# A three-stage transformer chain on one core: separate attention loops and the work between them, against one loop in which each batch's in-between work rides on the other batch's tiles

### What does this kernel compute?

```python
x = x + attn_a(layernorm(x))      # local attention: 16 heads of 8, window 128, mixed by a sigmoid gate
                                  # with a 64-token latent attention (4 heads of 8)
x = x + ffn(layernorm(x))         # ffn(x): x += attn(rmsnorm(x)) (causal, 16 heads of 8);
                                  #         x += silu(rmsnorm(x) @ up.T) @ down.T * (sum of the top-2 gate weights of 8)
x = x + attn_b(layernorm(x))      # 16 heads of 64, softmax over a 64 x 64 channel matrix per head
x = x + ffn(layernorm(x))
```

### What was edited?

The host program is rewritten around one list of steps: 6 stretches of 4 groups (local batch 0, local batch 1, then causal 0, 1, 0, 1), fully unrolled, where before there were three loops of 8 groups. The work between two loops of one batch (`pe_first`, `pe_latent`, `pe_after_a`, `pe_after_f`, `pe_channel`, `pe_before_loop`) is a Python generator; TensorE issues a piece of it ahead of a score tile of the other batch, and a yielded number says how many score tiles go by before the next piece. The work of a stretch starts at the second step of its first group after six tiles; what is left of it when the next batch's first max tile comes up (0.3 of the way through the stretch's last group) is issued at once (`beside.finish()`). Max tiles are placed by columns over the whole of the group before, where they stood in its first steps.

```diff
+    for g in groups:
+        p = g.plan
+        begin, end = (-1.0 + (BOUND_AT if g.hg == 0 else SOON_AT)), LATE_AT
+        for e in p.ring:
+            at = g.n + begin + (end - begin) * done / p.max_columns
...
+SOON_AT, BOUND_AT, LATE_AT, TURN_AT = 0.08, 0.3, 0.1, 0.05
...
-            pe_core(pe, sa, PLAN_A, lambda k: pe_early_heads(pe, sa, PLAN_A, "a", k))
-            pe_late_heads(pe, "a")
...
-            pe_ffn(pe, 0)
-            pe_attn_b(pe)
-            pe_ffn(pe, 1)
+            windows = [lambda: pe_in_first_loop(pe), lambda: pe_after_a(pe, 0, CE), lambda: pe_after_a(pe, 1, 2 * CE),
+                       lambda: pe_middle(pe, 0, 3 * CE), lambda: pe_middle(pe, 1, 4 * CE),
+                       lambda: pe_after_f(pe, 1, 0, 5 * CE)]
...
+                    up_to(ahead.n + cols / ahead.plan.columns)
+                    if ahead.hg == 0 and ka == 1 and m == 0:
+                        beside.work = windows.pop(0)()
+                        beside.left = 6
+                    beside.turn()
+                    if m == ST_RING:
+                        pe_values(pe, i, evacuated)
+                        evacuated += g.plan.steps[k][5]
+                    pe_score_tile(pe, ahead, ka, m)
...
+            beside.finish()
+            in_order(pe_after_f(pe, 1, 1, 6 * CE))
```

```diff
+        D_RING = Ring(mx, sem("max_bank_full"), sem("max_bank_empty"))
+        A_RING = Ring(st, sem("score_bank_full"), sem("score_bank_empty"))
```

```diff
-                    if mask is not None:
-                        mm = nc.tensor.matmul(bank[:, at:at + mask[1]], idb[:, :],
+            if mask is not None:
+                part = bank[:, 0:len(heads) * nq].rearrange("p (h q) -> p h q", h=len(heads))
+                mm = nc.tensor.matmul(part[:, :, 0:mask[1]], idb[:, :],
+                                      mask_t[:, None, mask[0]:mask[0] + mask[1]].broadcast_to([P, len(heads), mask[1]]),
...
-                    mm = nc.tensor.matmul(pv[j * VW:(j + 1) * VW, at:at + nq], VST[par][:, j, kb, :],
-                                          PR[:, half + j, 0:nq], start=new, stop=last, skip_group_check=True)
+                mm = nc.tensor.matmul(pv[j * VW:j * VW + HD + 1, at:at + nq], VALL[:, g.heads.start + j, kb, :],
+                                      PR[:, half + j, 0:nq], start=new, stop=last, skip_group_check=True)
```

More of the change, by code:

```diff
@@ L35 @@
 G = 4
[L36 removed]
+HG = H // G
 VW = 32
 PARTS = 3
[L39 to L41 removed]
+KROWS = PARTS * PARTS * HD
+ROWS = KROWS + 2
 KBLK = 5
@@ L52, with __init__ @@
 MAX_RING, ST_RING = 2, 3
+HQ = TPB // 2
+STORES = (PARTS + KBLK) * 16
+LOADS = 2 * PARTS * 16
 class Plan:
-    pass
+    def __init__(self, local):
+        self.local = local
+        self.steps = []
+        for c in range(CPB):
+            mine = []
+            for kb in range(TPB):
+                lo = kb * P
+                hi = min(lo + 2 * P, S) if local else S
+                q0, q1 = max(lo, c * CH), min(hi, (c + 1) * CH)
+                if q0 < q1:
+                    mask = (q0 - lo, q1 - q0) if local else (0, P) if q0 == lo else None
+                    mine.append((c, kb, q0, q1 - q0, mask))
+            for n, m in enumerate(mine):
+                self.steps.append((m[0], m[1], m[2], m[3], n == 0, n == len(mine) - 1, m[4]))
+        self.tiles = []
+        for s in self.steps:
+            per = 1 if s[3] > 256 else 2 if s[3] > P else 4
+            self.tiles.append([tuple(range(j, j + per)) for j in range(0, G, per)])
+        self.maxes = []
+        for qb in range(TPB):
+            k0 = max(0, (qb - 1) * P) if local else 0
+            nk = (qb + 1) * P - k0
+            per = 1 if nk > 512 else 2 if nk > 256 else 4
+            for j in range(0, G, per):
+                self.maxes.append((qb, tuple(range(j, j + per)), k0, nk))
+        self.second = min(n for n, m in enumerate(self.maxes) if m[0] >= HQ)
+        self.ring = list(range(len(self.maxes)))
+        self.ring.insert(self.second + MAX_RING, "a")
+        self.chunk = sum(s[0] == 0 for s in self.steps)
+        self.k_half = max(k for k, s in enumerate(self.steps) if s[0] == 0 or s[1] < HQ)
+        self.columns = sum(s[3] for s in self.steps) * G
+        self.max_columns = sum(m[3] * len(m[1]) for m in self.maxes)
@@ L59 @@
 class Sems:
     pass
[L63 to L143, removed]
@@ L146, in span, with __init__, fill, take @@
-def span(at, n):
-    return slice(at, at + n) if isinstance(at, int) else bass.ds(at, n)
+class Ring:
+    def __init__(self, banks, full, empty):
+        self.banks, self.full, self.empty = banks, full, empty
+        self.filled = self.taken = 0
+        self.at = {}
+        self.names = []
+        self.turns = []
+        self.marks = {}
+        self.due = []
+        self.made = set()
+    def fill(self, pe, name, turn="side"):
+        n = self.filled
+        self.filled += 1
+        self.at.setdefault(name, []).append(n + 1)
+        self.names.append(name)
+        self.turns.append(turn)
+        if n >= len(self.banks):
+            pe.wait_ge(self.empty, n - len(self.banks) + 1)
+        return self.banks[n % len(self.banks)]
+    def take(self, eng, name):
+        assert self.names[self.taken] == name, (self.names[self.taken], name)
+        self.taken += 1
+        eng.wait_ge(self.full, self.taken)
+        return self.banks[(self.taken - 1) % len(self.banks)]
+    def wait_drained(self, eng, name, n=-1):
+        eng.wait_ge(self.empty, self.at[name][n])
+    def wait_filled(self, eng, name, n=-1):
+        eng.wait_ge(self.full, self.at[name][n])
+    def mark(self, name):
+        self.marks[name] = self.filled
+    def need(self, name):
+        self.due.append((self.filled, name))
@@ new lines, in in_turn, with held @@
+def in_turn(ring, core, side):
+    work = {"core": core, "side": side}
+    rest = {"core": next(core, None), "side": next(side, None)}
+    due = list(ring.due)
+    def held(n):
+        return isinstance(rest["side"], str) and ring.marks[rest["side"]] > n
+    for n, turn in enumerate(ring.turns):
+        if turn == "core" and rest["side"] and not isinstance(rest["side"], str):
+            rest["side"] -= 1
+            if not rest["side"]:
+                rest["side"] = next(side, None)
+        while isinstance(rest["side"], str) and not held(n):
+            rest["side"] = next(side, None)
+        while due and due[0][0] <= n:
+            name = due.pop(0)[1]
+            while name not in ring.made:
+                assert rest["side"] and not held(n), (name, n, rest["side"], ring.names[n])
+                rest["side"] = next(side, None)
+        while rest[turn]:
+            assert not held(n), (rest["side"], n)
+            rest[turn] = next(work[turn], None)
+        rest[turn] = next(work[turn], None)
+    while rest["side"] is not None:
+        rest["side"] = next(side, None)
+    assert rest["core"] is None
@@ new lines, in in_order, with __init__, schedule @@
+def in_order(work):
+    for _ in work:
+        pass
+class Group:
+    def __init__(self, n, stage, b, hg, plan):
+        self.n, self.stage, self.b, self.hg, self.plan = n, stage, b, hg, plan
+        self.par = n % 2
+        self.at = (b * HG + hg) * S
+        self.heads = slice(b * H + hg * G, b * H + (hg + 1) * G)
+def schedule():
+    local, causal = Plan(True), Plan(False)
+    groups = []
+    for stage, plan in enumerate((local, causal, causal)):
+        for b in range(B):
+            for hg in range(HG):
+                groups.append(Group(len(groups), stage, b, hg, plan))
+    steps = [(g, k) for g in groups for k in range(len(g.plan.steps))]
+    events = []
+    for g in groups:
+        p = g.plan
+        begin, end = (-1.0 + (BOUND_AT if g.hg == 0 else SOON_AT)), LATE_AT
+        done = 0
+        for e in p.ring:
+            at = g.n + begin + (end - begin) * done / p.max_columns
+            if g.n == 0:
+                at = -1.0 if e == "a" or e < p.second + MAX_RING else LATE_AT * done / p.max_columns
+            events.append((at, len(events), g, e))
+            if e != "a":
+                done += p.maxes[e][3] * len(p.maxes[e][1])
+        events.append((g.n + end + TURN_AT, len(events), g, "b"))
+    events.sort(key=lambda e: e[:2])
+    return groups, steps, events
@@ new lines, in stage_no, with __init__, turn, finish @@
+        def stage_no(n, b):
+            return n * B + b
+        NORMS = {}
+        for name in ("a0", "a1", "f00", "f01", "m00", "b0", "f10", "m01", "b1", "f11", "m10", "m11"):
+            NORMS[name] = len(NORMS) + 1
+        block = ctx.enter_context(nc.Block())
+        class Beside:
+            def __init__(self):
+                self.work, self.left = None, 0
+            def turn(self):
+                if self.work is None:
+                    return
+                if self.left:
+                    self.left -= 1
+                    return
+                self.left = next(self.work, None)
+                if self.left is None:
```

(162 more changed lines are left out.)

1887 lines of the change are left out of this document (858 added, 1029 removed).

### What did one profiled run look like?

The page is one execution under the profiler, slowest core; times in us unless marked ns, Lnnn a source line. Parts: engine busy times, 40 slices in busy tenths (PEclk is TensorE's granted clock), DMA queues, the critical chain, the costliest instruction groups (busy, mean ns, idle before and its releaser), DMA issues.

```text
span 1082.3 us, 20154 instructions
## 1 busy us (share of the span) xinstructions
PE 937.4 (87%) x7261; PEld 524.3 (48%) x7261; DVE 687.1 (63%) x1269; ACT 524.2 (48%) x1017; POOL 98.9 (9%) x115
## 2 busy tenths in 40 slices
PE   1898999998458899999999899467899999999988
PEld 0486666665433344443444577343343444443467
DVE  7974644545876876667764346767776866667152
ACT  1431445454131466665666544132356666666752
POOL 9600000001430000000000000022000000000010
PEclk9867999999675999999999989686799999999999
DMA  5320422110041301110010000006221111110001
GB/s 166 108 59 1 123 60 76 44 46 2 0 132 34 101 24 45 45 45 22 22 45 2 1 1 1 1 9 158 64 60 31 33 29 45 44 44 1 2 1 39
DMA packets 49685, 47.80 MB, mean 44 GB/s; under 512 B 8744, under 2 KB 43216, under 8 KB 49488
## 3 DMA queue, kind: packets, MB, share of 16 engines
q1 hardware_dynamic: 47744, 46.30, 15.6%
q10 hardware_dynamic: 1872, 0.55, 0.3%
HBM read 32.80 MB, written 13.63 MB: 43 GB/s over the span
## 4 chain that ended last, share of the span: by engine, by line
PE 69%; DVE 20%; ACT 5%; issue 4%; DMA 1%; POOL 1%; SPq 0%; DVEq 0%; ACTq 0%
PE pv_bank L461 17%; PE score_bank L441 13%; PE max_bank L403 12%; DVE neg_max L1077 10%; PE score_bank L445 5%; PE max_bank L407 4%; PE max_bank L655 2%; ACT probs L785 2%; PE score_bank L663 2%; PE max_bank L511 2%; DVE normed L1020 1%; PE score_bank L519 1%; DVE stats L996 1%; PE max_bank L534 1%; DVE qk_rest L1042 1%
## 5 line engine op out<-in xcount | busy, mean ns | idle before, releaser
L785 ACT ACTIVATE probs<-score_bank 128x512 f32<-128x512 f32 (+2 forms) x784 | 393.8, 554 | 310.9 <-PE score_bank L445 218.0
L1077 DVE TENSOR_REDUCE neg_max<-max_bank 128x4 f32<-128x1024 f32 (+7 forms) x416 | 417.8, 1046 | 167.5 <-PE max_bank L407 166.9
L403 PE MATMUL max_bank<-k_rows,q_rows 96*128 96x256 bf16 (+3 forms) x1024 | 263.9, 327 | 38.8 <-DVE neg_max L1077 29.6
L441 PE MATMUL score_bank<-q_rows,k_rows 98*128 98x512 bf16 (+3 forms) x1056 | 281.2, 313 | 8.1 <-ACT probs L785 6.3
L461 PE MATMUL pv_bank<-probs,v_group 128*32 128x512 f32 (+3 forms) x2112 | 206.7, 463 | 0.3
L441 PEld LDWEIGHTS score_bank<-q_rows,k_rows 98*128 98x128 bf16 x1056 | 99.5, 99 | 171.9 <-ACT probs L785 85.7
L403 PEld LDWEIGHTS max_bank<-k_rows,q_rows 96*128 96x128 bf16 x1024 | 92.3, 101 | 129.5 <-DVE neg_max L1077 74.5
L407 PE MATMUL max_bank<-causal_n,ident_b 128*128 128x128 bf16 x512 | 109.7, 228 | 0.0
L445 PE MATMUL score_bank<-causal_t,ident_b 128*128 128x128 bf16 x512 | 101.2, 223 | 0.0
L1441 POOL COPY v_group<-v_all 128x288 f32 (+1 forms) x24 | 11.7, 494 | 635.3 <-PE pv_bank L461 623.8
L407 PEld LDWEIGHTS max_bank<-causal_n,ident_b 128*128 128x128 bf16 x512 | 52.0, 102 | 34.5 <-issue 6.8
(11 more groups left out here) (260 smaller groups left out, 893.2 us busy)
## 6 DMA issues: line engine op xcount, KB each, us to landing
q_rows<-qk_parts SPq DMA_DIRECT2D x144, 96.0 KB
k_rows<-qk_parts SPq DMA_DIRECT2D x144, 96.0 KB
qk_parts<-qk_split SPq DMA_DIRECT2D x48, 256.0 KB, 3.6
b_qkv_w<-L_attn_b_w_qkv SPq DMA_DIRECT2D x1, 1536.0 KB, 10.3
x<-L_attn_a_x SPq DMA_DIRECT2D x2, 512.0 KB, 5.6
out<-x SPq DMA_DIRECT2D x4, 256.0 KB, 2.3
q_rows<-neg_max_rows SPq DMA_DIRECT2D x48, 8.0 KB
b_out_w<-L_attn_b_w_out SPq DMA_DIRECT2D x1, 512.0 KB, 11.3
```

The costliest lines, as they stand in the source:

```text
L403: mm = nc.tensor.matmul(bank[:, at + k:at + k + w], QA[par][0:MROW, qb // HQ, j, qb % HQ * P:(qb % HQ + 1) * P], KA[par][0:MROW, j, k0 + k ...
L441: mm = nc.tensor.matmul(bank[:, at:at + nq], KA[par][:, j, kb * P:(kb + 1) * P], QA[par][:, c, j, q0 - c * CH:q0 - c * CH + nq], start=u = ...
L785: nc.scalar.activation(PR[:, half + heads[0]:half + heads[0] + nh, 0:nq], st[n % ST_RING][:, 0:nh * nq].rearrange("p (h q) -> p h q", h=nh ...
L1077: v.tensor_reduce(nmax[:, heads[0]:heads[0] + nh, qb], src[:, :, 0:nk], AX.X, ALU.max, negate=True).then_inc(s.mfree, 1)
```

### What were the times without the change?

| | |
|---|---|
| measured, 3 runs | median 1082.99 us (1077.71 to 1083.19) |
| span of the profiled execution | 1082.3 us |
| TensorE matmul busy | 937.4 us (87%), 7261 instructions |
| VectorE busy | 687.1 us (63%) |
| ScalarE busy | 524.2 us (48%) |
| GpSimd busy | 98.9 us (9%) |
| chain that ended last | PE 69%, DVE 20%, ACT 5%, issue 4% |
| first exponential of the local loop | between 100 and 110 us |
| last exponential of the local loop | between 250 and 260 us |
| last exponential of the second causal loop | between 1030 and 1040 us |
| granted TensorE clock, 280 to 340 us | 0.67 |
| granted TensorE clock, 340 to 560 us | 0.98 |
| granted TensorE clock, 680 to 740 us | 0.69 |

### Did it help?

Run time went up by 13.0%.

The changed kernel took a median of 1224.48 us (1213.36 to 1230.61, six runs) against 1083.06 us before: a ratio of 1.1299, 95% interval 1.1243 to 1.1354. It is 13% slower, and the prediction of 1000 us (940 to 1060) missed. The profiled execution has a span of 1211.6 us.

What follows compares the result with a forecast made beforehand. TensorE was taken to bound the loops, latency and a lowered clock the work between them. Loops 640, moved work 120, stops 150, head 58 and tail 42 made 1010, less some 10 for clock: 1000 us, range 940 to 1060.

Steps and rivals of the forecast that it cites:

- loops 640: In the loops: evenly spread max tiles give 31 to 32 us a causal group, 18 a local one, some 75 us less.
- work moved into them 120: Between the loops before: about 180 us of TensorE time moves into the loops, most of 140 adds to them, 120 us.
- stops at boundaries 150: At batch boundaries: work that does not fit stops the loop, about 40 us at each of three, 30 for latent work.
- head 58 and tail 42: Outside the loops: head falls to 58 us, one batch alone without latent work; tail to about 42, half the work.
- less 10 for a better clock: Whole kernel: the clock stays up beside a running loop, which takes off some 10 us.
- The turn count (147 asked, 116 offered): Causal stretch: middle work asks about 147 turns, about 116 are offered, so the last pieces are issued at once.
- The way to the slower side: In the loops: TensorE waits for side drains of VectorE's ring, loops stay 717 us, sum about 1090; slower had 0.11.

### Why was the prediction wrong?

The forecast was 1000 us from five terms: loops 640, work moved into them 120, stops at boundaries 150, head 58 and tail 42, less 10 for a better clock. The kernel took 1224.48 us, 13% more than before.

**The main cause.** Two costs that the change adds make up most of the loss, and they about add up. (1) SiLUs among exponentials: ScalarE loaded its function table 49 times at 1.28 us at the lines of the SiLUs and the loop's exponentials. With copies in the place of the SiLUs the kernel took 1171.07 us, and with the SiLUs kept but issued eight in a row 1171.69 us, 53 us less either way. (2) The batch boundaries stop TensorE's in-order queue until the next batch's Q and K have been split, stored and loaded back: 3, 16, 10, 16 and 16 us at the five boundaries, 62 us of waiting, against 29.2 us for VectorE's reductions over the whole kernel. With loads of old data, which need not wait for the new split and store, the kernel took 1162.39 us, 62 us less. With both removed it took 1103.48 us (ratio 1.0223), so 121 of the 141 us are these two; by the ratios to the kernel before it is 10.8 of 13.0 points.

**Why no gain was behind them.** A plain group, one with nothing issued among its tiles, took 33 us in the causal loops and 20.2 in the local one. The forecast expected the work between the loops to cost less inside them. In the kernel before, 147 us lay between the last exponential of the first causal loop (611.1 us) and the first of the second (758.2), and the next group took 14 us more than a plain one. Counted from the start of a group to the start of the next, against plain groups, this work cost both batches 143 + 14, about 156 us. In the changed kernel the two middle stretches exceed four plain groups by 111 and 110 us, together 221. Without the two costs above they exceed them by 75 and 76, together 151: only 5 us less than before the change. TensorE was the bound of the loop (busy for 94.5 of the 99.1 us of three plain groups before), and in such a stretch without the two costs it was busy for 56 us with side work: what rides along is paid in full and more. What the ride could save is the waits of a chain, and two batches side by side had already filled each other's. With all of the work put at the boundaries instead, one batch's middle took 125 us alone, and the kernel 1286.87 us: interleaving is worth 62 us here, but only against the split by batch that the change itself brings.

**Step by step.**

- *Loops of 31 to 32 us a group through evenly spread max tiles, 75 us saved: failed.* Part of it was a misreading: the exponentials of the kernel before ran from 102 to 262, 338 to 611 and 758 to 1031 us, so its loops took 707 us and not 717, and 376 us lay outside them. The 35 us a group came from these ends and from an average over a loop whose first group took 47 us at the low clock; the steady groups took 33 us before. With the even spread and nothing interleaved they took 32 to 34 us, and TensorE's waits for VectorE's reductions were 29.6 us before and 29.2 after. VectorE was not what held the loop. Local groups took 20 to 21 us with nothing interleaved (24 the first of each four), against 20.2 before. At the old price of a group the loops are 690 us and not 640.
- *120 us for the work inside the loops: failed, the largest miss.* Outside the five boundary groups the groups exceed their plain price by 233 us. The table changes, which the sum put at nothing, are 53 of it. TensorE's side work itself was larger as well: busy for 243 us between the first and the last exponential where 180 were estimated, and a product of the up projection took 829 ns where it took 629, as more of them ran at the low clock. A group with only the heads, turns and output projection took 43 us against 33.
- *Three stops of 40 us and one of 30: 150 us, measured 199, the side work issued in them included.* The three put at 40 us were about right (34, 43 and 42 us over a plain group). The one put at 30, the latent work in the local stretch, took 60, and one was missing: 20 us at the boundary where all side work was in time. There the store stood in SyncE's queue behind the last group's row copy (464.61 us), and the first max tile waited 10.4 us for its K. The turn count (147 asked, 116 offered) pointed at the wrong lever: with gaps short enough to fit, the kernel took 1224.33 us, as the groups ahead of the boundary grew by what it lost.
- *Head 58 and tail 42: about right.* The first exponential came at 55 us, and the last one ended at 1167 of 1212 us, a tail of 45.
- *A clock that stays up beside a running loop: failed.* The mean granted clock fell from 0.921 to 0.847, which at two levels is 371 us at 1.2 GHz against 171. TensorE was busy for 7.3 of the 18 us of a boundary stop (461 to 479), and for the 34 us after it, in which it was busy again for 32.4 us, the clock was 0.69 on average. By the Trainium skill, "TensorE: Matmul & The Clock Gate", section "What's actually happening", the array is at its lower clock until activity releases it. The low clock behind the stop agrees with that, but it lasted on while TensorE counted as busy: 0.50 from 479 to 490 us, with 10.9 of 11 us busy. How much of the loss is clock alone was not isolated; with the waits for K removed the clock rose only to 0.855.
- *The way to the slower side* was to be a loop stalled by the two-deep VectorE ring, at 1090 us. The outcome was slower for other reasons, and the max tiles' waits for that ring did not grow (29.6 and 29.2 us).

Against the forecast of 1000 us the loops are 50 us over, the work in them 113, the stops 49 and the tail 3; the head is 3 under, the last group took 10 less than a plain one, and the 10 us that the clock was to give back did not come. Together that is the 1212 us of the profiled execution.

What stays open is the last 2.2% with both costs removed. By its profiled execution (1095.9 us, against 1082.3 before) the head is 46 us shorter and the tail 6, while the part from the first local to the first causal exponential is 36 us longer and the causal part 29. In the local part the latent attention of both batches mostly runs at once in the fourth group (83 us against 20; granted clock 0.50 from 150 to 175 us), and at the middle boundaries the groups still took 58 and 61 us against 33. Neither was run by itself.

### What carries over to other kernels?

Before work is moved in among the tiles of a loop, ask what the loop's bound is and whether the work's functions share a table with the loop's: an engine at 48% of the span became the bound for 34 us when every other instruction changed its table. Two independent batches that run a latency-bound chain side by side already hide each other's waits; staggering them gives that up, and must earn more inside the loop than it loses at each handover. In an in-order queue, one transfer that can't start yet stops whatever stands behind it, so a store that the next stage needs should go into the queue ahead of a copy that cannot start yet. That order was not run by itself here.

### What did the runs show of the hardware?

A table change cost its 1.28 us load and nothing more that the timeline shows: the load at 575.07 us was followed by the activation at 576.37, that one (0.60 us) by the next load at 576.98, and an activation with no table change before it took the same 0.60 us. The Trainium skill, "ScalarE: Activation LUTs", section "What ACT_TABLE_LOAD costs", gives 1.283 us for the load, which agrees, and a drain of 1.38 us besides, which this trace does not show between these instructions; the measured 1.28 us decides. Its section "Table sets: the hidden batching unit" advises to group activations by set; eight SiLUs in a row did that here, and the kernel took 53 us less.

The changed kernel adds the masks of all heads in a bank by one matmul and reads 9 columns of V weights where 32 were read. TensorE's instructions fell from 7261 to 6769, and the steady group stayed about where it was (33 us before; 32.4 to 34 us in the kernel with nothing interleaved).
